# Second attention layer: scores as 64-row products on two halves of TensorE's rows

### Which function is being tuned?

```python
q = bit_linear(x, wq).reshape(B, N, 16, 16)
k = bit_linear(y, wk).reshape(B, S, 8, 16)
v = bit_linear(y, wv).reshape(B, S, 8, 16)
...
scores = jnp.einsum('bhgnd,bhsd->bhgns', q, k)
attn = jax.nn.softmax(scores, axis=-1)
out = jnp.einsum('bhgns,bhsd->bhgnd', attn, v)
...
```

### Which lines change?

The keys are kept once, unpadded: even key heads on rows 0-63, odd ones on rows 64-127. Each score product takes 64 rows, of the one half or the other; the even ones go to one bank, the odd ones to the other, issued in turn. The four stages of each kind become two (scores0, scores1; weights0, weights1), each filling both banks. A second stage waits until both banks of the first have been read. The maxima, now negated by the reduction, are spread over 128 columns of which 96 are zero, so that their transpose lies on both halves of the rows; "heads" holds ones where "minus" held -1. One copy (ScalarE) of the transposed keys takes the place of two (VectorE and ScalarE). VectorE's clears at the start go; GpSimd clears the new maxima buffer and fills v1 with ones. Two selects of GpSimd for "minus" become two additions for "heads".

```diff
@@ -62,10 +63,10 @@
 
 
 
-ONCE = {"ones": 2.49, "bias_rows": 5.05, "fold_qk": 6.9, "minus0": 8.25, "fold_vo": 11.86, "tern_sum": 12.61, "router_in": 14.29,
+ONCE = {"ones": 2.49, "bias_rows": 5.05, "fold_qk": 6.9, "minus": 8.25, "fold_vo": 11.86, "tern_sum": 12.61, "router_in": 14.29,
         "router_norm": 15.16, "tern_mean": 15.17, "tern_total": 15.18, "fold_bias": 15.31, "tern_scale": 16.78, "router_sim": 16.8,
         "router_cols": 17.96, "router_fold": 18.16, "tern_round0": 24.06, "tern_round2": 26.53, "tern_round1": 28.18, "tern_clip0": 31.1,
-        "tern_clip1": 31.78, "tern_clip2": 34.75, "minus1": 36.21}
+        "tern_clip1": 31.78, "tern_clip2": 34.75}
 ATTEND = {"ctx_T": (2.5, 6.54, 19.15, 19.38), "x_stats": (5.75, 5.42, 15.3, 17.93), "x_aggr": (6.21, 7.12, 16.02, 18.5),
           "x_T": (7.11, 8.24, 20.36, 21.42), "x_var": (7.13, 7.14, 16.79, 19.37), "x_norm": (7.2, 8.26, 19.05, 20.18),
           "queries": (10.13, 11, 21.86, 22.14), "softmax": (14.3, 16.04, 24.33, 25.63), "scores": (14.31, 14.32, 24.34, 24.45),
...
@@ -85,10 +86,22 @@
         "s1": (52.49, 57.85, 61.39, 66.06), "s2": (52.5, 57.87, 61.78, 66.11), "s3": (52.84, 58.96, 62.54, 67.4),
         "rounded": (52.85, 59.13, 63.32, 67.73), "x2_power": (52.86, 57.89, 60.24, 66.12), "rounded_T": (55.03, 60.31, 63.92, 68.68),
         "q_project": (56.45, 61.42, 65.55, 70.3), "q_split": (57.6, 61.41, 65.54, 70.28), "q_again": (57.88, 63.52, 66.47, 71.1),
-        "q_T": (59.21, 64.89, 67.74, 72.18), "max1": (60.6, 66.13, 69.89, 74.09), "max0": (61.81, 67.41, 70.29, 74.96),
-        "max3": (62.55, 68.22, 71.54, 75.86), "max2": (63.54, 68.89, 72.6, 77.17), "max_high": (64.86, 69.56, 73.33, 78.41),
-        "max_low": (64.88, 69.88, 73.81, 78.42), "max_T": (65.58, 70.49, 74.32, 79.09), "exp1": (66.48, 73.34, 75.01, 80.38),
-        "exp0": (66.74, 71.75, 75.74, 80.98), "exp3": (67.8, 74.37, 78.44, 81.65), "exp2": (69.57, 73.83, 78.46, 82.4),
+        "q_T": (59.21, 64.89, 67.74, 72.18),
+        "max_high": (64.86, 69.56, 73.33, 78.41),
+        "max_low": (64.88, 69.88, 73.81, 78.42), "max_T": (65.58, 70.49, 74.32, 79.09),
+       
+        "scores0": (60.6, 66.13, 69.89, 74.09),
+        "max0": (60.601, 66.131, 69.891, 74.091),
+        "max1": (61.81, 67.41, 70.29, 74.96),
+        "scores1": (63.537, 68.887, 72.597, 77.167),
+        "max2": (63.538, 68.888, 72.598, 77.168),
+        "max3": (63.539, 68.889, 72.599, 77.169),
+        "weights0": (66.48, 71.75, 75.01, 80.38),
+        "exp0": (66.481, 71.751, 75.011, 80.381),
+        "exp1": (66.74, 73.34, 75.74, 80.98),
+        "weights1": (69.567, 74.367, 78.457, 82.397),
+        "exp2": (69.568, 74.368, 78.458, 82.398),
+        "exp3": (69.569, 74.369, 78.459, 82.399),
         "weighted": (71.11, 76.53, 79.61, 85.15), "heads": (73.82, 78.43, 81.99, 86.71), "heads_T": (73.84, 78.93, 81.08, 85.92),
         "o": (74.95, 78.45, 82.41, 86.82), "o_stats": (75.73, 79.6, 82.64, 87.66), "o_aggr": (76.52, 80.37, 83.1, 87.81),
         "o_var": (77.15, 80.95, 83.3, 88.21), "o_gamma": (77.16, 80.96, 83.37, 88.28), "o_norm": (78.23, 81.48, 84.05, 89.07),
...
@@ -530,8 +543,7 @@
     def q_project(t):
         pe.wait_ge(s.x8, t + 1)
         pe.wait_ge(s.tern, 3)
-        pe.wait_ge(s.kT0, t + 1)
-        pe.wait_ge(s.kT1, t + 1)
+        pe.wait_ge(s.kT, t + 1)
         integer_product(Bk[t][:, 0:D], w.qT8["x"][t], w.tern[:, 0], s.qp)
 
     def q_T(t):
...
@@ -542,44 +554,49 @@
                               w.q4[t][:, 2 * c:2 * c + 2].rearrange("p h q d -> p (h q d)"), w.ident16[:])
         mm.then_inc(s.qt_ps, 1)
 
-    def maxima(n):
+    def scores_of_heads(half):
         def stage(t):
 
-            if n < 2:
+            if half == 0:
                 pe.wait_ge(s.qT0, t + 1)
                 pe.wait_ge(s.qT1, t + 1)
-            if n >= 2:
-                pe.wait_ge((s.mx0, s.mx1)[n % 2], t * 2 + 1)
-            bank = (Bk, A)[n % 2][t]
-            for h in range(4 * (n % 2), 4 * (n % 2) + 4):
-                mm = pe.matmul(bank[:, (h % 4) * P:(h % 4 + 1) * P], w.qT[t][:, h, :], w.kT[t][:, n // 2, h // 2, :],
-                               start=True, stop=True)
-            mm.then_inc((s.msc0, s.msc1)[n % 2], 1)
+            if half == 1:
+                pe.wait_ge(s.mx0, 2 * t + 1)
+                pe.wait_ge(s.mx1, 2 * t + 1)
+            for h in range(4):
+                for row, bank, done in ((0, Bk, s.msc0), (ROWS64, A, s.msc1)):
+                    mm = pe.matmul(bank[t][:, h * P:(h + 1) * P], w.qT[t][row:row + ROWS64, 4 * half + h, :],
+                                   w.kT[t][row:row + ROWS64, 2 * half + h // 2, :], start=True, stop=True)
+                    if h == 3:
+                        mm.then_inc(done, 1)
         return stage
 
     def max_T(t):
         pe.wait_ge(s.mxd, t + 1)
-        pe.transpose(Bk[t][0:2 * H, 0:P // 2].bitcast(BF16), w.mxd[t][:], w.identb[:]).then_inc(s.mx_ps, 1)
-
-    def exponents(n):
+        pe.transpose(Bk[t][:, 0:P // 2].bitcast(BF16), w.mxd[:, t, :], w.identb[:]).then_inc(s.mx_ps, 1)
+
+    def weights_of_heads(half):
         def stage(t):
 
-            if n < 2:
+            if half == 0:
                 pe.wait_ge(s.mxT, t + 1)
-                pe.wait_ge(s.minus, 2)
+                pe.wait_ge(s.heads, 2)
                 pe.wait_ge(s.v1, t + 1)
-            if n >= 2:
-                pe.wait_ge((s.exp0, s.exp1)[n % 2], t * 2 + 1)
-            bank = (A, Bk)[n % 2][t]
-            for c in range(2 * (n % 2), 2 * (n % 2) + 2):
-                at = (c % 2) * 2 * P
-                pe.matmul(bank[:, at:at + 2 * P], w.kT[t][:, n // 2, c, :],
-                          w.qT[t][:, 2 * c:2 * c + 2, :].rearrange("p h t -> p (h t)"),
-                          start=True, stop=False, skip_group_check=True)
+            if half == 1:
+                pe.wait_ge(s.exp0, 2 * t + 1)
+                pe.wait_ge(s.exp1, 2 * t + 1)
+            for c in range(2):
+                for row, bank in ((0, A), (ROWS64, Bk)):
+                    pe.matmul(bank[t][:, c * 2 * P:(c + 1) * 2 * P], w.kT[t][row:row + ROWS64, 2 * half + c, :],
+                              w.qT[t][row:row + ROWS64, 4 * half + 2 * c:4 * half + 2 * c + 2, :].rearrange("p h t -> p (h t)"),
+                              start=True, stop=False, skip_group_check=True)
                 for g in range(2):
-                    mm = pe.matmul(bank[:, at + g * P:at + (g + 1) * P], w.minus[:, KV * (n // 2) + 2 * c + g, :], w.mxT[t],
-                                   start=False, stop=True, skip_group_check=True)
-            mm.then_inc((s.esc0, s.esc1)[n % 2], 1)
+                    for row, bank, done in ((0, A, s.esc0), (ROWS64, Bk, s.esc1)):
+                        at = (2 * c + g) * P
+                        mm = pe.matmul(bank[t][:, at:at + P], w.heads[row:row + ROWS64, 4 * half + 2 * c + g, :], w.mxT[t][row:row + ROWS64],
+                                       start=False, stop=True, skip_group_check=True)
+                        if c == 1 and g == 1:
+                            mm.then_inc(done, 1)
         return stage
 
     def weighted(t):
...
@@ -738,9 +755,8 @@
         act.activation(w.vraw[t], Bk[t][:, D + P:2 * D].rearrange("p (h d) -> p h d", h=KV), ACT.Copy).then_inc(s.vraw, 1)
 
     def c_kT(t):
-        act.wait_ge(s.pads, 1)
         act.wait_ge(s.kt_ps, t + 1)
-        act.activation(w.kT[t][64:, 1], Bk[t][64:, 0:D].bitcast(F16).rearrange("p (c k) -> p c k", c=C4), ACT.Copy).then_inc(s.kT1, 1)
+        act.activation(flat(w.kT[t]), Bk[t][:, 0:D].bitcast(F16), ACT.Copy).then_inc(s.kT, 1)
 
     def rounded(t):
         act.wait_ge(s.scale, t + 1)
...
@@ -767,14 +783,14 @@
 
     def max_T(t):
         act.wait_ge(s.mx_ps, t + 1)
-        act.wait_ge(s.pads, 1)
-        act.activation(w.mxT[t][0:2 * H, :], Bk[t][0:2 * H, 0:P // 2].bitcast(BF16), ACT.Copy).then_inc(s.mxT, 1)
+        act.activation(w.mxT[t], Bk[t][:, 0:P // 2].bitcast(BF16), ACT.Copy).then_inc(s.mxT, 1)
 
     def weigh(n):
         def stage(t):
-            act.wait_ge((s.esc0, s.esc1)[n % 2], t * 2 + n // 2 + 1)
-            act.activation(flat(w.prT[t][:, n // 2, 4 * (n % 2):4 * (n % 2) + 4, :]), (A, Bk)[n % 2][t][:], ACT.Exp, scale=w.factor[:])\
-               .then_inc((s.exp0, s.exp1)[n % 2], 1)
+            half, row = n // 2, n % 2
+            act.wait_ge((s.esc0, s.esc1)[row], t * 2 + half + 1)
+            act.activation(flat(w.prT[t][:, row, 4 * half:4 * half + 4, :]), (A, Bk)[row][t][:], ACT.Exp, scale=w.factor[:])\
+               .then_inc((s.exp0, s.exp1)[row], 1)
         return stage
 
     def weighted(t):
...
@@ -868,24 +884,22 @@
 
     def ones(_):
 
-        pool.wait_ge(s.pads, 1)
+        pool.memset(w.mxd[:], 0.0).then_inc(s.blank, 1)
         for t in range(T):
-            pool.memset(w.v1[t][:, :, HD:HD + 1], 1.0).then_inc(s.v_ones, 1)
+            pool.memset(w.v1[t], 1.0).then_inc(s.blank, 1)
         at = 0
         for e, r in enumerate(RANKS):
```

(63 more changed lines are left out.)

### Where does the old version spend its time?

One profiled execution on the slowest core, in us unless ns is written; L12 is line 12 of the kernel. 1 busy time (PEld: TensorE's weight loads), 2 busy tenths in 40 slices (PEclk: granted clock), 3 DMA queues, 4 the chain that ended last, 5 costly groups with the idle time before them and its releaser, 6 DMA issues.

```text
span 129.5 us, 2971 instructions; the slowest of 8 cores (122.7 to 129.5 us)
## 1 busy us (share of the span) xinstructions
PE 108.9 (84%) x1046; PEld 77.8 (60%) x1046; DVE 93.8 (72%) x359; ACT 64.1 (50%) x169; POOL 40.0 (31%) x82
## 2 busy tenths in 40 slices
PE   3938944989999999999999569689999997769991
PEld 3927943767975994387534225469686572437750
DVE  6747209689877998455576735999878989999762
ACT  3014112286468141730145844999887697545530
POOL 6109000626707476010033601730001225344310
PEclk9999987588888888888888866888888888888886
DMA  6797999999999910494049900000000000000013
GB/s 79 151 276 155 264 314 357 315 326 334 359 321 324 349 73 13 122 127 81 8 103 122 99 0 0 5 0 0 0 5 0 0 8 0 0 0 0 3 41 122
DMA packets 6780, 15.72 MB, mean 121 GB/s; under 512 B 927, under 2 KB 5102, under 8 KB 5742
## 3 DMA queue, kind: packets, MB, share of 16 engines
q1 hardware_dynamic: 6766, 15.54, 45.5%
HBM read 12.91 MB, written 0.52 MB: 104 GB/s over the span
## 4 chain that ended last, share of the span: by engine, by line
PE 51%; DMA 15%; DVE 12%; SPq 7%; ACT 7%; issue 4%; POOL 2%; ACTq 0%; DVEq 0%
DMA router<-in_router 8%; DMA chosen<-tern_in 7%; PE bank_A L490 4%; PE bank_A L413 4%; PE bank_B L490 3%; PE bank_A L625 2%; PE bank_A L633 2%; SPq L294 2%; PE bank_A L522 2%; PE bank_A L590 2%; PE bank_A L469 2%; POOL o_rstd L842 2%; PE bank_A L440 2%; PE bank_B L404 2%; PE bank_A L327 2%
## 5 line engine op out<-in xcount | busy, mean ns | idle before, releaser
L327 PE MATMUL bank_A<-ident,arena 128*128 128x128 f32 x32 | 7.1, 315 | 2.1 <-ACT arena L653 1.3
L842 POOL TENSOR_TENSOR o_rstd<-o_vare,neghalf 128x1 f32<-128x1 f32 x4 | 2.9, 720 | 17.4 <-DVE o_vare L956 17.4
L842 POOL TENSOR_TENSOR f_rstd<-f_vare,neghalf 128x1 f32<-128x1 f32 x4 | 2.2, 550 | 16.6 <-DVE f_vare L956 16.6
L327 PEld LDWEIGHTS bank_A<-ident,arena 128*128 128x128 f32 x32 | 3.9, 153 | 4.3 <-ACT arena L653 2.3
L717 ACT ACTIVATE wvo_in<-bank_A 128x512 f32<-128x512 f32 x2 | 1.2, 597 | 10.5 <-PE bank_A L490 10.5
L337 PE MATMUL bank_B<-identb 128*128 128x128 bf16 x40 | 4.4, 313 | 2.3 <-POOL ident L833 2.3
L776 ACT ACTIVATE arena<-bank_B,factor 128x512 f32<-128x512 f32 x8 | 5.5, 689 | 0.9 <-PE bank_B L580 0.6
L1194 DVE TENSOR_REDUCE mx<-bank_A 128x4 f32<-128x512 f32 x8 | 5.5, 682 | 0.6 <-PE bank_A L555 0.6
L842 POOL TENSOR_TENSOR c_rms<-c_mse,neghalf 128x1 f32<-128x1 f32 x4 | 2.8, 697 | 9.6 <-DVE c_mse L1139 9.6
L1194 DVE TENSOR_REDUCE mx<-bank_B 128x4 f32<-128x512 f32 x8 | 5.5, 684 | 0.2 <-PE bank_B L555 0.2
L337 PEld LDWEIGHTS bank_B<-identb 128*128 128x128 bf16 x40 | 4.2, 149 | 2.3 <-POOL ident L833 2.3
(11 more groups left out here) (249 smaller groups left out, 355.2 us busy)
## 6 DMA issues: line engine op xcount, KB each, us to landing
w<-in_w SPq DMA_DIRECT2D x8, 1024.0 KB, 20.7
chosen<-wvo_in SPq DMA_DIRECT2D x8, 128.0 KB, 3.7
chosen<-tern_in SPq DMA_DIRECT2D x8, 128.0 KB, 4.8
tern_in<-in_tern SPq DMA_DIRECT2D x1, 768.0 KB, 10.4
b<-in_b SPq DMA_DIRECT2D x5, 128.0 KB, 9.0
x<-in_x SPq DMA_DIRECT2D x4, 128.0 KB, 7.1
ctx<-in_ctx SPq DMA_DIRECT2D x4, 128.0 KB, 7.6
wqk<-in_wqk SPq DMA_DIRECT2D x1, 512.0 KB, 5.3
```

What stands on the lines that cost most here:

```text
L327: mm = pe.transpose(bank[:, c * P:(c + 1) * P], t[:, c * P:(c + 1) * P], w.ident[:])
L842: pool.tensor_tensor(out, t, exponent[0:out.shape[0], 0:1].to_broadcast(list(out.shape)), ALU.pow).then_inc(done, 1)
```

### What were the times without the change?

| what | value |
|---|---|
| time, median of 3 runs | 129.01 us (128.86 to 131.62) |
| the profiled execution's span, slowest core (2) | 129.5 us |
| spans of all 8 cores | 122.7 to 129.5 us |
| granted clock, cores 2 and 3 / the other six | 0.82, 0.81 / 0.92 to 0.96 |
| busy, core 2: PE, DVE, ACT, POOL | 108.9, 93.8, 64.1, 40.0 us |
| one reduction of a bank (DVE) / exponential of a bank (ACT) | 0.68 / 0.69 us |
| VectorE's copy of half the transposed keys | 0.41 us |

### What was expected?

TensorE was taken to bound the slowest core in the second attention, with VectorE next; 2.0 + 0.4 - 0.5 = 1.9 us gain, giving 127.1 us, range 125.0 to 129.6.

### What happened to the run time?

Run time went up by 2.4%.

The changed kernel took 132.02 us (median of 4 runs, 130.95 to 134.28) beside 129.6 us for the kernel before (128.86 to 131.62): ratio 1.0244, 95% interval 1.0165 to 1.0323. It is slower beyond the noise: by 2.4 us between the medians and about 3 us by the ratio; whether by more than 2% the interval leaves open. The ratio leaves out the slower executions, in which a die ran longer at a lower clock or the time was over 1.5% above the fastest.

What follows compares the result with a forecast made beforehand.

Steps and rivals of the forecast that it cites:

- Both-bank waits cost 0.5 us in all: Second attention: second halves of scores and weights wait for both reductions or exponentials of the first; 0.5 us charged in all.
- TensorE bounds the slowest core, so the change gains 2.0 us there and 0.4 us from VectorE's missing copies: Second attention, slowest core: TensorE never idles in 14.5 us; VectorE, busy 12.51, becomes the bound; one 0.41 us copy goes.
- gain less: Cores at full clock gain less, but ended 4 to 7 us before the slowest, so they don't set the time.
- The row halves overlap to two thirds, which saves 3 us: Score products in the second attention, 9.1 us of 14.5: full overlap would save 4.6 us; two thirds, 3 us, was assumed.
- The strongest way to the other side: no overlap, and joint waits that cost 1.2 us, 130.2 us: Second attention: products still 0.065 us each, TensorE idle 0.3 us in eight second halves, half on the path; no separate chance.
- Start and tail: Start: VectorE's clears go, GpSimd gets a few, under memory loads, gaining nothing; tail: short operations that only move earlier.

Runs made afterwards that it cites:

- the first experiments: Three kernels run together beside the kernel before (129.26 us): 64 rows not joined, 129.13 us; 128 rows joined, 134.39; the change with second scores earlier, 131.17.

### Why was the prediction wrong?

The forecast was 127.1 us, 1.9 us less than before; measured were 132.02 us beside 129.6, ratio 1.0244.

**The main cause.** The change fills two banks in one stage of TensorE, so that stage can start only when both banks have been read. Before, one bank was filled while VectorE reduced, or ScalarE took the exponentials of, the other. With only the joining put into the old kernel, its products still of 128 rows, it took 134.39 us, ratio 1.0396 (1.0308 to 1.0484). With only the joining taken out of the changed kernel, its products still of 64 rows, it took 129.13 us, ratio 1.0032 (0.997 to 1.0094). Joining here means all that goes with such a stage: the wait for both banks and its place in the lists; no run takes these two wholly apart, but moving the second halves to the earlier places left most of the loss. From the first tile's query copy to the last tile's reciprocal the four kernels need, in medians over the cores:

| | stages of one bank | stages of two banks |
|---|---|---|
| 128-row products | 28.7 us (before) | 33.7 us |
| 64-row products | 28.3 us | 32.2 us (the change) |

Joining costs 5.0 us with the long products and 3.9 us with the short ones, after what its own fuller overlap gives back; the short products and the other edits give back 0.4 us in separate stages and 1.5 us in joined ones. Joined scores alone cost 2.1 us and joined weights alone 1.6 us.

**"Both-bank waits cost 0.5 us in all": the step that failed.** In place of 0.5 us the joining cost 3.9 us of the stretch. The charge was taken from the length of one reduction or exponential (0.68 us), without following what stands behind the wait in each engine's fixed list. VectorE's wait for scores grew from 0.2 to 2.9 us on one core; TensorE's waits there for maxima and exponentials came to 4.9 us (2.8 and 2.1). With the second half of the scores moved to the earlier place, VectorE waited only 1.4 us, but TensorE waited 3.3 us for VectorE, and the kernel still took 131.17 us (ratio 1.0169).

**"TensorE bounds the slowest core, so the change gains 2.0 us there and 0.4 us from VectorE's missing copies": this step failed too.** With the joining taken out, which leaves the forecast nothing to charge for, the kernel gained nothing: 129.13 us beside 129.26, and 28.3 us for the stretch in place of 28.7. (That kernel has about half of the change's overlap.) The reading was right for the trace, not for the time of 129 us. In the profile before, cores 2 and 3 ran at 0.81 of full clock, and TensorE was busy all or nearly all of the time from 87 to 101.5 us (14.50 and 14.37 us of 14.5); but none of the kernel's executions of 128.6 to 129.3 us beside the first experiments has a core below 0.89 on average, and cores near 0.8 come with 130.9 to 132.2 us. The other six cores of the profile ran nearly all of the stretch at full clock, with VectorE 93% busy on the one shown. That VectorE had no slack on them was seen as "gain less", not as "any new wait of VectorE's is a loss": their stretch went from 28.5 - 29.0 us to 30.8 us or more.

**"The row halves overlap to two thirds, which saves 3 us": the mechanism was right, the gross size too small.** Pairs start 0.00 to 0.01 us apart and follow each other at about 0.055 us at full clock, a full overlap. The Trainium skill, "TensorE: Matmul & The Clock Gate", section "The mechanism", has tiles in different row groups start about 4 ns apart; this trace agrees. All four tiles' products for scores and weights would take 4 x (32 x 0.055 + 8 x 0.11) = 10.6 us one after another, so some 5.3 us are saved (an estimate from these distances). Against it stands a cost that wasn't in the sum: each change between 64-row and 128-row products takes about 0.10 us more. The changed kernel has eleven groups of 64-row products on its slowest core, so up to 22 such changes, some 2 us by estimate. The Trainium skill, "TensorEngine Tiling (Array Packing)", section "Key Properties", says that changing the tiling mode drains TensorE; the 0.15 us in place of 0.055 between the two kinds agree. What was left of the gain fell on an engine that had to wait anyway: of the two kernels with joined stages, the one with short products needs 1.5 us less for the stretch.

**"The strongest way to the other side: no overlap, and joint waits that cost 1.2 us, 130.2 us".** This rival named the right wait, at a third of the 3.9 us that the joining cost, and with products that don't overlap, while they do.

**What the clock adds.** In the changed kernel seven of eight cores had a mean granted clock below full between 80 and 90 us (0.83 on five, 0.81 and 0.50 on two), in the profile before only the two at 0.81. The one changed core without it needed 30.8 us for the stretch, still 1.8 us or more above the full-clock cores before, and the median was 32.2; so about 1.4 us of the median loss go with the lower clock, an estimate from different cores of one execution and not an experiment of its own. It cannot be the main cause: the old kernel with joined stages was at or near full clock (0.94 to 1.00) and lost most.

**Start and tail.** No gain or loss was forecast for either. From the last reciprocal to the end the median core took 18.5 us before and after. The changed kernel reached the first tile's copy 0.7 us earlier (medians 77.4 and 76.7 us), but the kernel with 64-row products and separate stages has the same start and was at 77.4 us, so this is no gain that can be told from scatter.

### What carries over to other kernels?

Two banks with a stage each are a pipeline: one fills while the other is read. A stage that fills both at once, to overlap two small products, gives this up, and where a reduction of 0.68 us stands behind each bank's four products of 0.22 us it lost more here than the products saved. The overlap did not need it: with a bank and a stage each, neighbouring stages of opposite row halves overlapped as well, about half as much in all. Look at whether the engine that reads the banks had any idle time before. To judge such a change, follow each new wait through the fixed lists of all engines and on cores at every clock, not only on the slowest one of one profile; and check that this profile's cores have the clocks that go with the time you start from.

### What did the runs show of the hardware?

- Products on rows 0-63 and 64-127, each with 128 columns of weights and a bank of its own, overlap fully: 0.00 to 0.01 us between the starts of a pair, about 0.055 us from pair to pair at full clock, the time of a single 128-row product. They need not come from one stage: products of two separate stages started 0.01 to 0.02 us apart.
- Going from 64-row to 128-row products, or back, took some 0.10 us more than between two of a kind (0.15 us in place of 0.055; four transposes 0.32 us in place of 0.23).
- Kernels with 64-row products show a lower granted clock on more cores in the stretch: between 80 and 90 us it was under 0.94 on 7 of 8 cores of the change, on 3 of 8 with 64-row products in separate stages, and on none with 128-row products in joined stages (0.94 to 1.00). The kernel before had its two cores at 0.81. One core of the change, from the windows view of core 4:

```profile
76.00:78.00 2.00, 0.42 (x3) 0.14 (x4) 1.88 (x9) 2.00 (x8) 1.30 (x3) 1.00 0.00 0
...
80.00:90.00 10.00, 8.37 (x85) 5.05 (x86) 7.11 (x22) 6.90 (x15) 0.55 (x1) 0.50 0.00 0
90.00:92.00 2.00, 2.00 (x35) 1.50 (x32) 0.76 (x2) 1.91 (x4) 0.00 (x0) 0.96 0.03 8
```

- There TensorE was busy for 0.42 of 2 us at the full clock of 2.4 GHz, and then ran from 80 to 90 us at 0.50, the lower level of 1.2 GHz. The means of 0.83 of other cores are from stretches at both levels. But a core of the old kernel with joined stages was busy for 0.73 of 2 us (82 to 84 us) and stayed at 1.00, so what brings the fall is not shown.
- With 64-row products in separate stages, the three cores that fell (one had 0.64 from 88 to 98 us, with TensorE then busy all of the time) needed 31.3 to 31.4 us for the stretch, the other five 27.9 to 28.3: by estimate from the cores of one execution the lower clock cost some 3 us, more than the 0.4 us that the change of products gave.
